# A two-stage start rebuilt: two padded images, statistics one image ahead, constants in the same stage, and a pixel table of two pixels a row

## The chip, the cores and the metric

The kernel runs on one core of a Trainium2 chip. The metric is the time of one execution on the device, in microseconds, the lower the better. Profiled executions are read with the same unit; one of them is one execution, and its own time stands beside the median of plain runs.

## What is computed

The program takes an image batch x of 4 images, 128 channels, 64 x 64 pixels, through two layers. Layer 0 adds a deformable 3 x 3 convolution of the group-normalised images. Layer 1 is attention with 16 heads of 8 channels and a small feed-forward part, and then a layer of 64 experts. Only layer 0 matters for the change:

```python
x = x + conv(group_norm(x))            # 32 groups of 4 channels

om = conv3x3(x, offset_w) + offset_b   # 27 channels: 9 taps of (dy, dx) and 9 masks
pos_y = clip(base_y + inner_y + off_y, 0, h + 1);  y1 = floor(pos_y);  lh = pos_y - y1
pos_x = clip(base_x + inner_x + off_x, 0, w + 1);  x1 = floor(pos_x);  lw = pos_x - x1
v1, v2 = pad_x[n, y1, x1],     pad_x[n, y1, x1 + 1]
v3, v4 = pad_x[n, y1 + 1, x1], pad_x[n, y1 + 1, x1 + 1]
value = ((1-lh)*(1-lw)*v1 + (1-lh)*lw*v2 + lh*(1-lw)*v3 + lh*lw*v4) * sigmoid(mask)
out = einsum('nhwkc,ock->nohw', value, dcn_w)
```

So each output pixel reads, for each of its 9 taps, the four pixels around a position that is computed from the data, weighs them, and multiplies the 9 x 128 values with a matrix.

## The kernel before

The program is a row of stages, each a block of its own with a program for each engine, and all engines meet between blocks. `build` calls `stage_constants` (L1859), `stage_offsets` (L123), `stage_conv_first`, `stage_main`, `stage_ffn_last` and `stage_experts`. Order inside a stage is written out by hand with semaphores.

`stage_constants` loads nine constants (identity, image rows, angles, the convolution's matrix and others) with nine transfers from SyncE's queue (L1866); VectorE then makes a half-precision copy of the identity (L1873) and the cosine of one of them (L1874, helper lines L109 to L120). Nothing else runs meanwhile.

`stage_offsets` prepares, for each of the 4 images, the positions and weights of all taps, and a table in device memory from which later stages gather. It goes over the images one after the other. SyncE first loads two images (`x_ch`, L158, 2 MB each), then four constants (L160), then writes zeros over the edges of the table (L165) and waits for these. VectorE clears one padded image `xpad` and the PSUM tiles (L182 to L185), waits for the four constants, and then per image (two slots in a loop of two turns):

- statistics: 8 BATCH_NORM_STATS over the image (L194), their aggregate, and, through two small TensorE matmuls with `gmat` (L271) that average over 4 channels, mean and variance of each group; an inverse square root in 11 small steps (L98 to L103);
- the normalised image is written into the interior of `xpad` (L208), after the transposes of the image before have read it; then TensorE runs the offsets' convolution (L279): 2 halves x 9 taps x 4 bands of 8 rows, the four bands in different columns of the array; each matmul stands in the trace as two, so 144 an image;
- ScalarE copies the two halves out with their bias (L255), TensorE turns them (L286), VectorE copies them into `om` (L217);
- VectorE computes clipped positions, their floors, the index of the row in the table (L221 to L233) and, after a sigmoid by ScalarE (L262), the four weights of each tap (L236 to L243);
- meanwhile TensorE transposes all 36 blocks of 128 pixels of `xpad` (L296) in 9 groups of 4, ScalarE copies each group into `pix` (L260), and when all 9 are there SyncE writes `pix` to the table four times (L175).

The table's row for a pixel holds four pixels side by side, 4 x 128 numbers or 2 KB: the pixel, its right neighbour, the one below, and that one's right neighbour. Each of the four writes puts the same 2.36 MB, shifted, in another quarter of the rows. SyncE's queue also carries the load of image b + 2 (L170), which waits until image b has been normalised, and stands ahead of image b's table writes. At the end of the stage SyncE waits for all writes.

The next stage (`stage_conv_first`) copies weights and indices of a tile of 128 pixels (L405, L407), and GpSimd gathers one 2 KB row for each of the 128 pixels and each tap (L382). The attention stage gathers the same way in its background (L553).

Of the kernel before, what the change touches and what calls it, by code (L numbers as in the profile page):

```python
# [24 lines left out]
CORNERS = (0, 1, PADW, PADW + 1)  # L25
# [97 lines left out]
def stage_offsets(nc, d, r, stack):  # L123
# [8 lines left out]
    xpad = sb("xpad", [P, PADPIX])  # L132
    zero = sb("zero", [P, 4 * P])
# [9 lines left out]
    consts, x_read, edges = sem("c1_consts"), sem("x_read"), sem("edges")  # L143
# [5 lines left out]
    sig, summed = sem("sig"), sem("summed")  # L149
    interior = xpad[:, 0:PADW * (SIDE + 2)].rearrange("p (y x) -> p y x", x=PADW)  # L150
    DVE_STEPS = 36
# [3 lines left out]
    @block.sync  # L155
    def _(sp):
        for b in range(SLOTS):
            sp.dma_start(x_ch[b][:], d.x[b]).then_inc(x_loaded[b], 16)  # L158
        for dst, src in ((offw, d.offw), (offb, d.offb), (base, d.base), (gmat, d.gmat)):
            sp.dma_start(dst[:], src).then_inc(consts, 16)  # L160

        sp.wait_ge(init, 1)
        for i in range(IMAGES):
            for row in (i * TROWS, (i + 1) * TROWS - P):
                sp.dma_start(d.table[row:row + P, :], zero[:]).then_inc(edges, 16)  # L165
        sp.wait_ge(edges, 2 * IMAGES * 16)
        for b in range(IMAGES):
            if b + SLOTS < IMAGES:
                sp.wait_ge(x_read, b + 1)
                sp.dma_start(x_ch[b % SLOTS][:], d.x[b + SLOTS]).then_inc(x_loaded[b % SLOTS], 16)  # L170
            sp.wait_ge(tr_free, (b + 1) * GROUPS)
            for c, off in enumerate(CORNERS):
                row = b * TROWS + MARGIN - off
                dst = d.table[row:row + PADPIX, c * P:(c + 1) * P]
                sp.dma_start(dst.rearrange("(i p) c -> p i c", p=P), pix[b % SLOTS][:]).then_inc(tables[b % SLOTS], 16)  # L175
        for s in range(SLOTS):
            sp.wait_ge(tables[s], IMAGES // SLOTS * 64)

    @block.vector
    def _(dve):  # L180
        v = nc.vector
        v.memset(zero[:], 0.0).then_inc(init, 1)  # L182
        v.memset(xpad[:], 0.0).then_inc(init, 1)
        for h in range(2):
            v.memset(ps_conv[h][:], 0.0).then_inc(init, 1)  # L185
        dve.wait_ge(init, 4)
        dve.wait_ge(consts, 64)
        with dve.Fori(0, IMAGES // SLOTS) as i:
            for s in range(SLOTS):
                b = i * SLOTS + s  # L190
                st = Steps(dve, dv, b * DVE_STEPS)
                dve.wait_ge(x_loaded[s], (i + 1) * 16)
                for j in range(8):
                    last = v.bn_stats(bn[:, j, :], x_ch[s][:, j * 512:(j + 1) * 512])  # L194
                st.link(last)
                dve.sem_inc(summed, 1)
                st.link(v.bn_aggr(agg[:], bn[:].rearrange("p a b -> p (a b)")))
                v.tensor_copy(gs[:, 0:1], agg[:, 0:1]).then_inc(stat_ready, 1)
                dve.wait_ge(group_ready, 2 * b + 1)
                st.link(v.tensor_copy(gs[:, 1:2], ps_g[:, 0:1]))  # L200
                st.link(v.tensor_tensor(gs[:, 2:3], agg[:, 0:1], gs[:, 1:2], ALU.subtract))
                st.link(v.tensor_tensor(gs[:, 2:3], gs[:, 2:3], gs[:, 2:3], ALU.mult))
                v.tensor_tensor(gs[:, 3:4], gs[:, 2:3], agg[:, 1:2], ALU.add).then_inc(stat_ready, 1)
                dve.wait_ge(group_ready, 2 * b + 2)
                st.link(v.tensor_scalar(gs[:, 4:5], ps_g[:, 1:2], 1e-5, None, ALU.add))
                rsqrt(nc, st, gs[:, 5:6], gs[:, 4:5], gs[:, 6:7], gs[:, 7:8])
                dve.wait_ge(tr_full, b * GROUPS)
                v.tensor_scalar(interior[:, 1:SIDE + 1, 1:SIDE + 1], x_ch[s][:].rearrange("p (y x) -> p y x", x=SIDE),  # L208
                                gs[:, 1:2], gs[:, 5:6], ALU.subtract, ALU.mult).then_inc(padded, 1)
                dve.wait_ge(padded, b + 1)  # L210
                dve.sem_inc(x_read, 1)
                for h in range(2):
                    dve.wait_ge(om_full, 2 * b + h + 1)

                    src = ps_om[:, h, :].rearrange("p (t j c) -> p j t c", t=4, c=32)[:, :, :, 0:OUTS]
                    dst = om[:, 16 * h:16 * h + 16, :].rearrange("p (j t) c -> p j t c", t=4)
                    v.tensor_copy(dst, src).then_inc(om_read, 1)  # L217
                dve.wait_ge(om_read, 2 * b + 2)
                py, px, fy, fx, t0, mask = [q[:] for q in pos]
                for q, axis in ((py, 0), (px, 1)):  # L220
                    st.link(v.tensor_tensor(q, om[:, :, axis:18:2], base[:, axis], ALU.add))  # L221
                    st.link(v.tensor_scalar(q, q, 0.0, SIDE + 1.0, ALU.max, ALU.min))
                for q, f in ((py, fy), (px, fx)):

                    st.link(v.tensor_scalar(f, q, MAGIC, MAGIC, ALU.add, ALU.subtract))
                    st.link(v.tensor_tensor(t0, f, q, ALU.is_gt))
                    st.link(v.tensor_tensor(f, f, t0, ALU.subtract))
                    st.link(v.tensor_tensor(q, q, f, ALU.subtract))
                flat = lambda q: q.rearrange("p t k -> p (t k)")
                st.link(v.scalar_tensor_tensor(out=t0, in0=fy, scalar=float(PADW), in1=fx, op0=ALU.mult, op1=ALU.add))  # L230
                idx = r.idx[:, bass.ds(b * (TILES * TAPS), TILES * TAPS)]

                st.link(v.tensor_scalar(idx, flat(t0), r.image_row[:, bass.ds(b, 1)], None, ALU.add))  # L233
                dve.wait_ge(sig, b + 1)
                wt = r.wts[:, bass.ds(b * TILES, TILES)]
                st.link(v.tensor_scalar(fy, py, -1.0, 1.0, ALU.mult, ALU.add))  # L236
                st.link(v.tensor_tensor(fy, fy, mask, ALU.mult))
                st.link(v.tensor_tensor(py, py, mask, ALU.mult))
                v.tensor_tensor(wt[:, :, :, 1], fy, px, ALU.mult)
                v.tensor_tensor(wt[:, :, :, 3], py, px, ALU.mult)  # L240
                st.link(v.tensor_scalar(fx, px, -1.0, 1.0, ALU.mult, ALU.add))
                v.tensor_tensor(wt[:, :, :, 0], fy, fx, ALU.mult)
                st.link(v.tensor_tensor(wt[:, :, :, 2], py, fx, ALU.mult))  # L243
                assert st.n == DVE_STEPS, st.n

    @block.scalar
    def _(act):
        act.wait_ge(consts, 64)
        with act.Fori(0, IMAGES // SLOTS) as i:
            for s in range(SLOTS):  # L250
                b = i * SLOTS + s
                for h in range(2):
                    act.wait_ge(conv_full, 2 * b + h + 1)
                    act.wait_ge(om_full, 2 * b)
                    nc.scalar.activation(om_ch[h][:], ps_conv[h][:], ACT.Identity, bias=offb[:]).then_inc(conv_read, 1)  # L255
                for g in range(GROUPS):
                    act.wait_ge(tr_full, b * GROUPS + g + 1)
                    if g == 0:
                        act.wait_ge(tables[s], i * 64)
                    nc.scalar.copy(pix[s][:, 4 * g:4 * g + 4, :].rearrange("p a c -> p (a c)"), ps_t[:, g % 2, :]).then_inc(tr_free, 1)  # L260
                act.wait_ge(om_read, 2 * b + 2)
                nc.scalar.activation(pos[5][:], om[:, :, 2 * TAPS:], ACT.Sigmoid).then_inc(sig, 1)  # L262

    @block.tensor
    def _(pe):
        pe.wait_ge(consts, 64)
        pe.wait_ge(init, 4)
        with pe.Fori(0, IMAGES) as b:
            for k, col in ((0, 0), (1, 3)):
                pe.wait_ge(stat_ready, 2 * b + k + 1)  # L270
                nc.tensor.matmul(ps_g[:, k:k + 1], gmat[:], gs[:, col:col + 1], start=True, stop=True).then_inc(group_ready, 1)  # L271
            pe.wait_ge(padded, b + 1)
            pe.wait_ge(conv_read, 2 * b)
            for h in range(2):
                for k in range(TAPS):
                    ky, kx = divmod(k, 3)
                    for j in range(4):
                        y = 8 * (4 * h + j) + ky
                        last = nc.tensor.matmul(ps_conv[h][32 * j:32 * j + OUTS, :], offw[:, k, :], interior[:, y:y + 8, kx:kx + SIDE],  # L279
                                                start=(k == 0), stop=(k == TAPS - 1))  # L280
                last.then_inc(conv_full, 1)
            for h in range(2):
                pe.wait_ge(conv_read, 2 * b + h + 1)
                pe.wait_ge(om_read, 2 * b)
# [3 lines left out]
            for g in range(GROUPS):  # L288

                if g >= 2:  # L290
                    pe.wait_ge(tr_free, b * GROUPS + g - 1)
                elif g == 0:
                    pe.wait_ge(tr_free, b * GROUPS)
# [1592 lines left out]
```

## Time and profile before

| what | value |
|---|---|
| time, median of 3 runs | 8842.83 us (8822.09 to 8852.32) |
| time of the profiled execution | 8853.85 us |
| its span in the profile | 8852.0 us |
| ScalarE busy, share of the span | 7662.0 us, 87% |
| TensorE busy, share of the span | 7474.6 us, 84% |
| VectorE busy, share of the span | 3784.7 us, 43% |
| TensorE's granted clock, mean | 0.947 of full speed |
| bytes moved by DMA | 491.61 MB, 56 GB/s on average |

Engines stand by their short names: PE is TensorE's matmul and PEld its weight load, DVE VectorE, ACT ScalarE, POOL GpSimd, SP SyncE, and a q behind a name is the engine's own sequence of waits and DMA issues. Times are microseconds from the start of the span. "x8" counts the instructions of a row; the number in brackets at the end of a row is the idle time of the engine ahead of it, and behind the arrow stands what ended it; "issue" there means that the profile shows nothing that it waited for. Matmuls overlap, so TensorE's busy time is not its time at peak. The granted clock is a share of 2.4 GHz and has two levels, 1.00 and 0.50.

### The profile page before, as it was taken

The numbers are of one execution on the slowest core, as the hardware profiler recorded it, in microseconds if no ns is written. First come the engines' busy times: TensorE is split into PE (matmuls) and PEld (weight loads), VectorE is DVE, ScalarE is ACT, GpSimd is POOL, SyncE is SP. The second block draws the span as 40 slices with busy tenths as digits, with TensorE's granted clock in tenths as the row PEclk, the third lists the DMA queues.
The fourth block names the chain that finished last, engine by engine and source line by source line (L and its number), as shares of the span: only waits on it lengthen the run. The fifth ranks groups of instructions, "written<-read, shape, count | busy, mean of one in ns | idle before, by whom it ended". The sixth has DMA issues, their size and how long they took to land. (4 is left out here: it accounts for less than half of the span.)

```text
span 8852.0 us, 171835 instructions
## 1 busy us (share of the span) xinstructions
PE 7474.6 (84%) x59195; PEld 2106.3 (24%) x59195; DVE 3784.7 (43%) x14439; ACT 7662.0 (87%) x6205; POOL 1124.4 (13%) x1165
## 2 busy tenths in 40 slices
PE   4354989998999999999999999999998888888836
PEld 1343222222222222222222222222222121212223
DVE  4566333333334544554555445554542232314342
ACT  1222999999999999999999999999999999998832
POOL 0553111111111111111111111111100000000000
PEclk8676999999999999999999999999999999999967
DMA  6553111111111111111111111111100000000026
GB/s 210 167 152 103 50 49 50 48 49 47 47 47 49 49 51 52 51 52 48 51 46 51 52 53 50 50 51 48 45 11 9 7 9 7 9 5 13 13 82 190
DMA packets 514918, 491.61 MB, mean 56 GB/s; under 512 B 228057, under 2 KB 417177, under 8 KB 513570
## 3 DMA queue, kind: packets, MB, share of 16 engines
q0 software_dynamic: 92880, 304.42, 11.6%
q1 hardware_dynamic: 421202, 176.26, 7.6%
q8 instruction: 498, 8.16, 0.4%
q14 instruction: 338, 2.77, 0.1%
HBM read 398.77 MB, written 81.79 MB: 54 GB/s over the span
## 5 line engine op out<-in xcount | busy, mean ns | idle before, releaser
L921 ACT ACTIVATE e<-sc 128x1536 f32<-128x1536 f32 x5376 | 7280.8, 1678 | 177.3 <-PE sc L852 171.1
L871 PE MATMUL acc<-e,v_cur 128*9 128x512 f32 x32256 | 4329.8, 601 | 9.8 <-DVE acc_sb L803 9.8
L852 PE MATMUL sc<-b_unit,a_cur 32*128 32x512 f16 x16384 | 2183.2, 388 | 627.1 <-ACT e L921 569.1
L852 PEld LDWEIGHTS sc<-b_unit,a_cur 32*128 32x128 f16 x16384 | 538.7, 91 | 4555.0 <-ACT e L921 4143.3
L553 POOL DMA_INDIRECT corners<-table,idx_st x873 | 836.9, 959 | 4781.6 <-ACT e L921 4685.0
L871 PEld LDWEIGHTS acc<-e,v_cur 128*9 128x9 f32 x32256 | 486.0, 88 | 964.4 <-issue 953.0
L577 DVE SCALAR_TENSOR_TENSOR val<-corners,w_st,val 128x128 f32<-128x128 f32 x2619 | 711.1, 344 | 1.8
L803 DVE COPY acc_sb<-acc 128x512 f32<-128x512 f32 x129 | 89.2, 691 | 1371.2 <-PE acc L871 1350.6
L500 PE MATMUL cf_ps_t<-ident,cf_val 128*128 128x128 f32 x1152 | 173.9, 311 | 267.6 <-DVE cf_val L421 154.6
L475 ACT COPY cf_val_t<-cf_ps_t 128x512 f32<-128x512 f32 (+1 forms) x96 | 44.3, 479 | 393.0 <-PE cf_ps_t L500 281.1
L382 POOL DMA_INDIRECT cf_corners<-table,cf_idx x288 | 287.2, 997 | 462.8 <-DVE cf_idx L407 235.9
L591 DVE COPY val_t<-misc 128x512 f32<-128x512 f32 (+1 forms) x288 | 160.7, 558 | 432.1 <-PE misc L624 430.9
L632 PE MATMUL misc<-dcnw,val_t 128*128 128x128 f32 x1728 | 243.8, 286 | 0.0
L500 PEld LDWEIGHTS cf_ps_t<-ident,cf_val 128*128 128x128 f32 x1152 | 162.5, 224 | 277.4 <-issue 272.0
L632 PEld LDWEIGHTS misc<-dcnw,val_t 128*128 128x128 f32 x1728 | 207.3, 191 | 43.5 <-issue 43.5
L814 DVE RECIPROCAL rs<-misc 128x16 f32<-128x16 f32 x129 | 33.0, 256 | 390.2 <-PE misc L825 389.8
L754 DVE COPY a_next<-misc 128x1024 f16<-128x1024 f16 (+1 forms) x64 | 44.2, 691 | 353.7 <-PE misc L766 349.1
L600 DVE TENSOR_TENSOR t_out<-misc,xt 128x128 f32<-128x128 f32 x96 | 28.0, 291 | 379.8 <-PE misc L632 379.8
L575 DVE TENSOR_SCALAR val<-corners,w_st 128x128 f32<-128x128 f32 x873 | 180.0, 281 | 12.5 <-DVE ctx_t L816 12.2
L1017 DVE TENSOR_SCALAR val_t<-misc 128x512 f32<-128x512 f32 x96 | 66.4, 691 | 254.6 <-PE misc L1052 254.6
L421 DVE SCALAR_TENSOR_TENSOR cf_val<-cf_corners,cf_w,cf_val 128x128 f32<-128x128 f32 x576 | 157.3, 345 | 41.1 <-issue 18.8
L921 ACT ACTIVATE e_tail<-sc 128x1024 f32<-128x1024 f32 x128 | 173.6, 1356 | 0.0
(345 smaller groups left out, 4687.1 us busy)
## 6 DMA issues: line engine op xcount, KB each, us to landing
table<-pix SPq DMA_DIRECT2D x16, 2304.0 KB, 18.4
ew<-in_ew SPq DMA_DIRECT2D x16, 1024.0 KB, 8.0
ew<-in_ew SPq DMA_DIRECT2D x64, 256.0 KB, 6.6
corners<-table,idx_st POOLq DMA_INDIRECT x873
x_ch<-in_x SPq DMA_DIRECT2D x4, 2048.0 KB, 11.0
qn<-q SPq DMA_DIRECT2D x64, 128.0 KB
ctx<-ctx_t SPq DMA_DIRECT2D x128, 64.0 KB, 1.8
out<-xn_ch SPq DMA_DIRECT2D x32, 256.0 KB, 2.1
```

Of the source, the lines that this page charges most:

```text
L382: pool.indirect_dma_start(corners[j][:, k, :], None, d.table, bass.IndirectOffsetOnAxis(idx_st[j][:, k:k + 1], 0)).then_inc(gathered[j], 16)
L421: last = v.scalar_tensor_tensor(out=dst, in0=src, scalar=wt, in1=dst, op0=ALU.mult, op1=ALU.add)
L500: last = nc.tensor.matmul(ps_t[at % 2][:, (k - g0) * P:(k - g0 + 1) * P], val[j % 2][c][:, k, :], r.ident[:], start=(c == 0), stop=(c == 1))
L553: pool.indirect_dma_start(self.corners[s][:, k, :], None, self.d.table, bass.IndirectOffsetOnAxis(self.idx_st[s][:, k:k + 1], 0)).then_inc ...
L575: last = v.tensor_scalar(val[:, k, :], src, wt, None, ALU.mult)
L577: last = v.scalar_tensor_tensor(out=val[:, k, :], in0=src, scalar=wt, in1=val[:, k, :], op0=ALU.mult, op1=ALU.add)
L591: m.dve_give(v.tensor_copy(self.val_t[:, g0 * P:g1 * P], m.bank[:, 0:(g1 - g0) * P]))
L632: last = self.nc.tensor.matmul(m.bank[:, 0:P], self.val_t[:, k * P:(k + 1) * P], self.r.dcnw[:, k, :], start=(k == 0), stop=(k == TAPS - 1))
L803: self.nc.vector.tensor_copy(self.acc_sb[:], self.acc[:]).then_inc(self.acc_read, 1)
L852: last = self.nc.tensor.matmul(self.sc[k % self.SC][:, i, :], self.a[rows, t * P:(t + 1) * P], self.bst[u % 2][rows, :], start=True, stop= ...
L871: last = self.nc.tensor.matmul(self.acc[32 * h:32 * h + self.E1, :], self.v[:, t, h, :], self.e_of(j)[:, i, :], start=(t == 0), stop=(t == ...
L921: self.nc.scalar.activation(self.e_of(j)[:], self.sc[k % self.SC][:, 0:width, :], ACT.Exp, scale=1.0 / HD ** 0.5).then_inc(self.exp_done, 1)
```

## The change

- `stage_constants` goes. Its nine loads are issued by SyncE in the offsets stage, behind the first image and the four small constants and ahead of the second image; its VectorE instructions come between the statistics of the first and of the second image. TensorE waits for the nine loads ahead of its first transposes.
- There are two padded images, both cleared at the start. VectorE runs `normalise(b + 1)` (statistics and padding) ahead of `indices(b)` (positions and weights). TensorE's two group matmuls for image b + 1 stand in the second half of image b's convolution, behind its first and its fourth tap.
- A row of the table holds two pixels: the pixel and the one below. The gather sees the table as a column of single numbers, starts at 256 times the row and takes 512 numbers, so it reads a row and the next one, which are the pixel, the one below, the right neighbour and that one's below. The order of the four weights follows, and the index is multiplied by 256. Each image is written twice instead of four times.
- The loops over images are written out, with constants in the waits.

```diff
-CORNERS = (0, 1, PADW, PADW + 1)
+BELOW = (0, PADW)
...
-    xpad = sb("xpad", [P, PADPIX])
-    zero = sb("zero", [P, 4 * P])
+    xpad = [sb(f"xpad{s}", [P, PADPIX]) for s in range(SLOTS)]
+    zero = sb("zero", [P, 2 * P])
...
     def _(sp):
-        for b in range(SLOTS):
-            sp.dma_start(x_ch[b][:], d.x[b]).then_inc(x_loaded[b], 16)
-        for dst, src in ((offw, d.offw), (offb, d.offb), (base, d.base), (gmat, d.gmat)):
+        sp.dma_start(x_ch[0][:], d.x[0]).then_inc(x_loaded[0], 16)
+        for dst, src in ((gmat, d.gmat), (offw, d.offw), (offb, d.offb), (base, d.base)):
             sp.dma_start(dst[:], src).then_inc(consts, 16)
+        for place, name in zip(places, SHARED):
+            sp.dma_start(place[:], d.shared[name]).then_inc(shared, 16)
+        sp.dma_start(x_ch[1][:], d.x[1]).then_inc(x_loaded[1], 16)
...
-            for c, off in enumerate(CORNERS):
+            for c, off in enumerate(BELOW):
                 row = b * TROWS + MARGIN - off
-                dst = d.table[row:row + PADPIX, c * P:(c + 1) * P]
+                dst = d.rows[row:row + PADPIX, c * P:(c + 1) * P]
...
+        def normalise(b):
+            s = b % SLOTS
+            dve.wait_ge(x_loaded[s], (b // SLOTS + 1) * 16)
...
+            if b >= SLOTS:
+                dve.wait_ge(tr_full, (b - 1) * GROUPS)
...
-                st.link(v.tensor_scalar(idx, flat(t0), r.image_row[:, bass.ds(b, 1)], None, ALU.add))
+            st.link(v.tensor_scalar(idx, flat(t0), 2.0 * P, r.image_row[:, b:b + 1], ALU.mult, ALU.add))
...
-                v.tensor_tensor(wt[:, :, :, 1], fy, px, ALU.mult)
+            v.tensor_tensor(wt[:, :, :, 2], fy, px, ALU.mult)
...
+        normalise(0)
+        dve.wait_ge(shared, 16 * len(places))
+        st.link(v.tensor_copy(r.ident16[:], r.ident[:]))
+        cosine(nc, st, r.cos_ry[:], *(q[:] for q in scratch))
         dve.wait_ge(consts, 64)
+        for b in range(IMAGES):
+            if b + 1 < IMAGES:
+                normalise(b + 1)
+            indices(b)
...
     def _(pe):
+        def group(b, k):
+            pe.wait_ge(stat_ready, 2 * b + k + 1)
+            col = (0, 3)[k]
+            nc.tensor.matmul(ps_g[:, k:k + 1], gmat[:], gs[:, col:col + 1], start=True, stop=True).then_inc(group_ready, 1)
+
         pe.wait_ge(consts, 64)
-        pe.wait_ge(init, 4)
-        with pe.Fori(0, IMAGES) as b:
-            for k, col in ((0, 0), (1, 3)):
-                pe.wait_ge(stat_ready, 2 * b + k + 1)
-                nc.tensor.matmul(ps_g[:, k:k + 1], gmat[:], gs[:, col:col + 1], start=True, stop=True).then_inc(group_ready, 1)
+        pe.wait_ge(init, 5)
+        for k in range(2):
+            group(0, k)
+        for b in range(IMAGES):
             pe.wait_ge(padded, b + 1)
...
                         last = nc.tensor.matmul(...)
+                    if h == 1 and k in (0, 3) and b + 1 < IMAGES:
+                        group(b + 1, k // 3)
                 last.then_inc(conv_full, 1)
+            if b == 0:
+                pe.wait_ge(shared, 16 * len(places))
...
-        self.table = inner("table", (IMAGES * TROWS, 4 * P))
+        self.rows = inner("table", (IMAGES * TROWS, 2 * P))
+
+        self.table = self.rows.rearrange("r (c o) -> (r c) o", o=1)
...
-        "image_row": rep(np.arange(IMAGES) * TROWS + MARGIN).astype(np.float32),
+        "image_row": rep((np.arange(IMAGES) * TROWS + MARGIN) * 2 * P).astype(np.float32),
...
-            stage_constants(nc, d, r, body)
```

## Rows read from the trace of the kernel before

**Rows 1.** The page: the span, and one of its costliest groups of instructions.
```profile
span 8852.0 us, 171835 instructions
...
L921 ACT ACTIVATE e<-sc 128x1536 f32<-128x1536 f32 x5376 | 7280.8, 1678 | 177.3 <-PE sc L852 171.1
```

**Rows 2.** Stretches: length, busy time of each engine, granted clock, DMA share, GB/s.
```profile
0.00:12.70 12.70, 0.00 (x0) 0.00 (x0) 2.74 (x16) 0.00 (x0) 0.20 (x4) 1.00 0.38 116
12.70:28.70 16.00, 0.00 (x0) 0.00 (x0) 5.35 (x4) 0.04 (x1) 0.00 (x0) 1.00 0.91 329
...
73.50:86.00 12.50, 1.18 (x4) 1.00 (x4) 10.31 (x27) 0.00 (x0) 0.00 (x0) 0.50 0.96 286
205.30:235.20 29.90, 0.00 (x0) 0.00 (x0) 0.00 (x0) 0.00 (x0) 0.00 (x0) 0.50 0.92 279
```

**Rows 3.** Waits, 0 to 236: who for whom, us in total, times, longest.
```profile
DVE om L217 <- PE ps_om L286: 76.3, 8, 19.1
...
PE ps_g L271 <- DVE gs L198: 70.4, 4, 34.3
...
DVE bn L194 <- DMA gmat<-in_gmat: 9.4, 1, 9.4
```

**Rows 4.** Instructions in order of time, first image: start, length, engine, line, operation.
```profile
0.76 0.39 SPq L1866 DMA_DIRECT2D ident<-in_ident  x1
...
12.94 0.48 DVE L182 MEMSET zero<- 128x512 f32 x1 [0.67 <-PEq L1859]
14.34 3.90 DVE L183 MEMSET xpad<- 128x4608 f32 x1 [0.91 <-issue]
...
28.72 4.85 DVE L194 BATCH_NORM_STATS2 bn<-x_ch 128x6 f32<-128x512 f32 x8 [9.35 <-DMA gmat<-in_gmat]
...
41.49 18.06 PE L279 MATMUL ps_conv<-xpad,offw 128*27 128x512 f32 x144 [5.16 <-DVE xpad L208]
...
67.50 23.22 SPq L175 DMA_DIRECT2D table<-pix  x4
...
69.36 0.31 DVE L236 TENSOR_SCALAR pos<-pos 128x288 f32<-128x288 f32 x1 [1.33 <-ACT pos L262]
```

**Rows 5.** Instructions in order of time, second image.
```profile
73.50 4.84 DVE L194 BATCH_NORM_STATS2 bn<-x_ch 128x6 f32<-128x512 f32 x8
...
79.11 0.59 PE L271 MATMUL ps_g<-gs,gmat 128*128 128x1 f32 x2 [12.25 <-DVE gs L198]
...
80.53 0.59 PE L271 MATMUL ps_g<-gs,gmat 128*128 128x1 f32 x2 [0.83 <-DVE gs L203]
...
86.03 17.96 PE L279 MATMUL ps_conv<-xpad,offw 128*27 128x512 f32 x144 [4.92 <-DVE xpad L208]
...
92.66 0.11 PEld L279 LDWEIGHTS ps_conv<-xpad,offw 128*27 128x27 f32 x4 [0.32 <-issue]
...
105.50 0.61 DVE L217 COPY om<-ps_om 128x432 f32<-128x432 f32 x1 [0.28 <-PE ps_om L286]
...
115.96 0.67 DVE L243 TENSOR_TENSOR wts<-pos 128x288 f32 x1
```

**Rows 6.** Instructions in order of time, last image and the next stage's first.
```profile
174.57 18.08 PE L279 MATMUL ps_conv<-xpad,offw 128*27 128x512 f32 x144 [4.92 <-DVE xpad L208]
...
235.24 0.18 DVE L405 COPY cf_w<-wts 128x36 f32<-128x36 f32 x1 [29.97 <-PEq L1840]
```

**Rows 7.** Stretches, as in rows 2: transposes, and a convolution's start.
```profile
65.00:67.00 2.00, 1.67 (x12) 1.12 (x12) 1.84 (x5) 1.49 (x4) 0.00 (x0) 1.00 0.00 0
86.00:88.00 2.00, 1.97 (x12) 0.56 (x16) 0.00 (x0) 0.00 (x0) 0.00 (x0) 0.50 0.95 290
```

**Rows 8.** The line of the next stage's gathers, and what GpSimd waited for.
```profile
L382 POOL DMA_INDIRECT cf_corners<-table,cf_idx x288: 940/946/1294, 236.4 to 749.3; - x144
...
  DVE cf_val L419: 104.0, 19
...
  DVE cf_stat L82: 42.9, 7
```

More of the change, by code:

```diff
@@ L164, in _ @@
             for row in (i * TROWS, (i + 1) * TROWS - P):
-                sp.dma_start(d.table[row:row + P, :], zero[:]).then_inc(edges, 16)
+                sp.dma_start(d.rows[row:row + P, :], zero[:]).then_inc(edges, 16)
         sp.wait_ge(edges, 2 * IMAGES * 16)
@@ L181, in _ @@
         v = nc.vector
+        st = Steps(dve, dv)
         v.memset(zero[:], 0.0).then_inc(init, 1)
-        v.memset(xpad[:], 0.0).then_inc(init, 1)
+        for s in range(SLOTS):
+            v.memset(xpad[s][:], 0.0).then_inc(init, 1)
         for h in range(2):
             v.memset(ps_conv[h][:], 0.0).then_inc(init, 1)
-        dve.wait_ge(init, 4)
-        dve.wait_ge(consts, 64)
[L188 to L231, printed above, removed]
-                st.link(v.tensor_scalar(idx, flat(t0), r.image_row[:, bass.ds(b, 1)], None, ALU.add))
[L234 to L238, printed above, removed]
-                v.tensor_tensor(wt[:, :, :, 1], fy, px, ALU.mult)
[L240 to L244, printed above, removed]
@@ L248, in _ @@
         act.wait_ge(consts, 64)
[L249 to L253, printed above, removed]
-                    act.wait_ge(om_full, 2 * b)
[L255 to L262, printed above, removed]
+        for b in range(IMAGES):
+            s = b % SLOTS
+            for h in range(2):
+                act.wait_ge(conv_full, 2 * b + h + 1)
+                if b:
+                    act.wait_ge(om_full, 2 * b)
+                nc.scalar.activation(om_ch[h][:], ps_conv[h][:], ACT.Identity, bias=offb[:]).then_inc(conv_read, 1)
+            for g in range(GROUPS):
+                act.wait_ge(tr_full, b * GROUPS + g + 1)
+                if g == 0 and b >= SLOTS:
+                    act.wait_ge(tables[s], b // SLOTS * 32)
+                nc.scalar.copy(pix[s][:, 4 * g:4 * g + 4, :].rearrange("p a c -> p (a c)"), ps_t[:, g % 2, :]).then_inc(tr_free, 1)
+            act.wait_ge(om_read, 2 * b + 2)
+            if b:
+                act.wait_ge(wts_ready, b)
+            nc.scalar.activation(pos[5][:], om[:, :, 2 * TAPS:], ACT.Sigmoid).then_inc(sig, 1)
```

90 lines of the change are left out of this document (61 added, 29 removed).

## The prediction, made before the change was run

> **What bounds the kernel now.** I read the page first, then the offsets stage by stretches, its waits, and its instructions in order of time. The page [rows 1] shows ScalarE with the exponentials of the attention stage busy 7280.8 of 8852.0 us: nothing of the change touches that, so all it can win lies ahead, in the constants and offsets stages, which end where the next stage's first copy starts, at 235.24 [rows 6]. The stretches [rows 2] show five different limits in these 235 us: loads of constants with one engine finishing them (0 to 12.7), loads of images and zeroing of table edges at 329 GB/s (12.7 to 28.7), a statistics chain in which TensorE does 1.18 us in 12.5 us (73.5 to 86.0, once an image), TensorE's convolution, and at the end 29.9 us in which no engine works and the queue writes the table at 279 GB/s. The waits [rows 3] name the same: TensorE waits 70.4 us for VectorE's statistics in four waits, VectorE waits 76.3 us for TensorE's offsets in eight. One works while the other rests; nothing overlaps between images. The four images' convolutions start at 41.49, 86.03, 129.72 and 174.57 [rows 4 to 6] (the third, of the same form, has no row there), 44.4 us apart, and table writes start 7.95 us after a convolution's end (41.49 + 18.06 = 59.55, then 67.50 [rows 4]). Four table writes take about 34 us, less than 44.4, so only the last image's writes are exposed.
>
> **The start.** The constants block with its barrier goes: the first image load is issued where the first constant is now, about 0.8 instead of 12.77. VectorE now has two padded images to clear. From the first memset at 0.9: 0.25 for the smaller zero tile (half of 0.48), a gap of 0.91 as before, twice 3.90 [rows 4], two PSUM clears of 0.5: 10.9 us. One 2 MB image lands 8 us after its issue (2.1 MB at the 329 GB/s of [rows 2] and a start-up), so the memsets and not the load decide, and statistics begin at 10.9 instead of 28.72. VectorE no longer waits for the constants there (9.4 us [rows 3]); TensorE does, and theirs (0.47 MB queued right behind the first image) land near 12, ahead of the first group matmul at 16.5. From the start of statistics to the first convolution is 12.77 us (28.72 to 41.49 [rows 4]): first convolution at 23.7. Saved: 17.8. The moved cosine chain (16 instructions, 2.74 us [rows 2], 3.3 with what lies between them) is issued by VectorE behind that, while TensorE convolves, so it delays only the next image's statistics, to 27.0. The second image's load is now behind nine constants (1.5 MB): 6.1 MB in all at 329 GB/s end at about 21 to 24, before 27.0; if it came 2 us after that, TensorE would still not wait, as below.
>
> **One image.** Let t be the start of statistics for the next image. In [rows 5] the first group matmul comes 5.61 after t (73.50 to 79.11). Now it stands in the second half of the current convolution. The second group matmul followed 1.42 later (80.53); now three taps of the convolution lie between. At full clock a set of four weight loads and their matmuls takes 0.43 (0.11 and 0.32 [rows 5]), two of these make a tap, so 0.86 a tap: 5.61 + 0.59 + 2.58 = 8.78. From there to the padded image are 5.50 (80.53 to 86.03): t + 14.3. TensorE finishes the convolution after five more taps: 8.78 + 0.59 + 4.30 = t + 13.7. VectorE's second copy of the offsets comes 1.51 after a convolution's end (103.99 to 105.50), t + 15.2, after the padding, and 11.13 later (105.50 to 116.63) the weights are done: t + 26.3, the next t. TensorE's own work for an image is 7.35 of transposes and 15.5 of convolution (36 times 0.43, without a cold start) with two group matmuls, 24 us: so **VectorE sets the pace, 26.3 us an image instead of 44.4**, and TensorE waits in the middle of its convolution, for the statistics, 2.5 to 3.6 us. That wait is the new one, and half a convolution, the offsets' turn and the transposes are queued behind it.
>
> In order: first convolution 23.7, its half (18.06 - 9 x 0.86 = 10.3) and one tap to 34.9, statistics ready at 27.0 + 5.6 = 32.6, no wait; second group matmul 38.1, convolution ends 43.0, offsets copied from 44.5, weights done at 44.5 + 11.13 + 1.33 (VectorE's wait for the first sigmoid [rows 4]) = 57.0. Second t 57.0, convolution ends 70.7; third t 83.3, convolution ends 97.0; transposes to 104.4; the last convolution has no group matmuls and starts warm, 15.5, to 119.9; its tables are issued 7.95 later, at 127.8. The fourth image's load is issued behind the first two table writes (50.9): 6.8 MB, landed by about 77, needed at 83.3. The writes to the two-pixel table are halved: per image 2 x 2.36 MB, 17 us at 279 GB/s, so each image's are done before the next image's begin 27 us later. The last two end at 127.8 + 16.9 + 0.9 (the 0.9 is what four writes, from 174.57 + 18.08 + 7.95 = 200.6 to 235.24 [rows 6], take over 9.44 MB at 279 GB/s): **145.6 instead of 235.24, 89.6 us less.** By parts: start 17.8, three image periods 133.1 to 80.7 (52.4), last convolution warm 2.6, last writes 16.9.
>
> **What follows the stage.** The gathers read 512 elements of 4 bytes as before, at a start counted in elements; the wider run is two neighbouring rows. The weights' order changes, with the same instructions; the index instruction has two operations in place of one, costed at zero, being one pass over the same 288 elements a partition. No row shows a gather with this view of the table, so its cost is bounded: at one end nothing, the same bytes; at the other, runs of 1 KB instead of 2 KB, twice as many, taking GpSimd twice 946 ns [rows 8]. I take zero, since bytes and the index per partition are those of the row. A gain there is possible if overlapping reads are cheaper; the queue carried 286 GB/s in [rows 2] and gathers ask for 262 KB each 1.25 us, 210 GB/s, so it isn't what limits: at most a few us.
>
> **Clock.** TensorE's granted clock stays at 1.00 through the transposes (65 to 67 [rows 7]) and is 0.50, its 1.2 GHz level, when a convolution starts after the statistics chain (86 to 88), in which TensorE idled for 12 us. So in my order the second to fourth convolutions start warm. The page "TensorE: Matmul & The Clock Gate" of the Trainium skill, section "Part 4: PE-mode transpose", says that transposes don't count as busy for this clock; by that rule all convolutions would start cold, and the sum would lose 2.6 us for the last one (the others have TensorE waiting anyway). The row at 65 to 67 speaks against it. What the new waits of 2.5 to 3.6 us do is not shown by a row of equal length. If the clock fell in each, three taps cost 2.6 more on VectorE's loop and five taps 4.3 more before the offsets, twice, and the last convolution 2.6: 16 us at most. I take zero, nearer to the short waits in the transposes.
>
> **Unrolled loops.** Every image now has its own code. The price of an engine held up with nothing to wait for is VectorE's 0.91 us ahead of a memset [rows 4]. Ten of those in the stage would be 9 us; I take zero, since the later instructions of the same first pass follow each other without a gap.
>
> **Sum.** The profiled execution took 8853.85 us (span 8852.0): minus 89.6 is 8764. The median of the runs shown, 8842.83, lies 11 lower; the same 89.6 off it gives **8753**. The three runs spread over 30 us (8822 to 8852), so a median can be off by some 10 for that alone.
>
> **Rivals.**
> (1) *The gather gets dearer, and the kernel slower.* 288 gathers feed the stage after, and GpSimd waits there for VectorE 104.0 + 42.9 us [rows 8], say 155 with the small waits. If each gather takes 946 ns more, 272 us are added, 155 of them possibly in these waits: 117 to 272 on top, less 89.6: 8870 to 9025. It decides from (89.6 + 155) / 288 = 0.85 us a gather upwards at the latest, from 0.31 where no wait absorbs it. For it: the table's row is now 1 KB, and a gather crosses rows. Against it: the destination row is still 2 KB in one piece. I give it 5%. Much further in the same direction goes a rule of the Trainium skill, "DMA: Bandwidth & Descriptors", section "Rules for kernel authors": a non-contiguous last dimension becomes one descriptor an element; the new view's last dimension is one element. By that rule a gather would be 128 x 512 pieces; estimated at the price of the table writes' 512-byte pieces (286 GB/s), that is 117 us a gather and over 30 ms more for the 288. The 512 numbers are neighbours, so I give it 1%.
> (2) *Stalls take back a part*: the clock falls in every wait (16) and code or loads come late (9): 89.6 - 25 = 65 gained, 8778. 12%.
> (3) *The writes stay the limit*: if a write of the table took as long as two now, the last image would still need 34 us and the writes 34 a period, over VectorE's 26.3: end at 50.9 + 4 x 34 = 187, 48 us gained, 8795. Against it: the share of the queue was 0.96 at 286 GB/s with pieces of 512 bytes [rows 2], which stay 512. 4%.
>
> **Chances and range.** Forecast 78%. 0.3% of the time, about what a measurement of this kernel can tell from no change, is 26.5 us; rivals 2 and 3 are still faster than that. Faster 0.91, same 0.03 (several losses together), slower 0.06. The range takes in the clock, the late starts and the spread of runs, and at the fast end 10 us more than the sum: 8732 to 8793.
>
> **To see in the changed profile.** The first convolution at 23.7; later ones 27 to 28 apart; TensorE waiting for the statistics copy of VectorE in three convolutions, none in the first; VectorE hardly waiting for the offsets; the clock at 1.00 from the second convolution on; last table writes issued at 128, the next stage's first copy at 146; gathers of 946 ns; and the rest, 8617 us, unchanged. Wrong would be a gather over 1.2 us, a stage end after 175, or a rest that grew by over 25 us.

## The result, and the profile after

The changed kernel takes 8701.92 us (median of 8 runs, 8693.12 to 8723.37) against 8846.14 us of the kernel before in the same session (median of 8, 8822.09 to 8855.29): a ratio of 0.9844, with an interval of 0.983 to 0.9858, some 144 us less. The prediction said 8753, 90 us less, and its range ended at 8732: the direction was right and the size was not.

The first reading is where these lie. Four starts, read from the instructions in order of time, cut the spans of the two profiled executions, 148.7 us apart, into the same parts:

| part | before, us | after, us | less, us |
|---|---|---|---|
| start to the first gather of the next stage (constants and offsets) | 236.41 | 149.81 | 86.60 |
| first gather to the first exponential | 615.4 | 612.6 | 2.8 |
| first exponential to the last (the attention stage) | 7551.1 | 7490.8 | 60.3 |
| last exponential to the end of the span | 449.2 | 450.1 | -0.9 |
| span | 8852.0 | 8703.3 | 148.7 |

The stages that the change touches gained what was forecast, within 3 us. The other 60 us come from a stage in which the change edits no line (only its background gathers read the new table). On the page of the changed kernel the same group as in [rows 1] shows it: the exponentials are as long as before, but ScalarE waits for TensorE's scores 117.2 us in place of 171.1.

```profile
span 8703.3 us, 171523 instructions
...
L946 ACT ACTIVATE e<-sc 128x1536 f32<-128x1536 f32 x5376 | 7277.6, 1681 | 120.2 <-PE sc L877 117.2
```

**The offsets stage.** Instructions of the changed kernel in order of time, all engines, as in [rows 4 to 6]:

```profile
6.87 3.90 DVE L188 MEMSET xpad<- 128x4608 f32 x1 [0.91 <-issue]
...
11.93 4.84 DVE L197 BATCH_NORM_STATS2 bn<-x_ch 128x6 f32<-128x512 f32 x8
...
24.31 11.29 PE L301 MATMUL ps_conv<-xpad,offw 128*27 128x512 f32 x80 [4.82 <-DVE xpad L211]
...
35.54 0.38 PE L286 MATMUL ps_g<-gs,gmat 128*128 128x1 f32 x2
...
35.85 2.78 PE L301 MATMUL ps_conv<-xpad,offw 128*27 128x512 f32 x24
...
38.56 0.38 PE L286 MATMUL ps_g<-gs,gmat 128*128 128x1 f32 x2
...
50.52 8.79 PE L301 MATMUL ps_conv<-xpad,offw 128*27 128x512 f32 x80
...
57.20 4.85 DVE L197 BATCH_NORM_STATS2 bn<-x_ch 128x6 f32<-128x512 f32 x8
...
62.69 0.38 PE L286 MATMUL ps_g<-gs,gmat 128*128 128x1 f32 x2 [3.38 <-DVE gs L200]
...
63.01 4.47 PE L301 MATMUL ps_conv<-xpad,offw 128*27 128x512 f32 x24
...
84.63 4.84 DVE L197 BATCH_NORM_STATS2 bn<-x_ch 128x6 f32<-128x512 f32 x8
...
90.13 0.38 PE L286 MATMUL ps_g<-gs,gmat 128*128 128x1 f32 x2 [1.96 <-DVE gs L200]
...
130.35 6.79 SPq L178 DMA_DIRECT2D table<-pix  x2
...
148.64 0.18 DVE L430 COPY cf_w<-wts 128x36 f32<-128x36 f32 x1 [13.94 <-PEq L1866]
```

Statistics start at 11.93 and the first convolution at 24.31 (41.49 before). The statistics of the following images start at 57.20 and 84.63, so an image now costs 27.4 us. In the first convolution the group matmuls find their data ready; in the second and third TensorE waits 3.38 and 1.96 us for them. The last table writes are issued at 130.35 and the next stage begins at 148.64 (235.24 before). The waits of the stage, 0 to 150, against [rows 3]: VectorE waited 76.3 us for the offsets and now 13.0, of which 11.1 are the last image, when it has no further statistics to do; TensorE waited 70.4 us for the statistics and now 22.9, of which 17.5 are the start.

```profile
PE ps_g L286 <- DVE gs L200: 22.9, 3, 17.5
...
DVE om L222 <- PE ps_om L313: 13.0, 7, 11.1
```

Stretches of the changed kernel around the wait in the second convolution, then behind the wait in the third (columns as in [rows 2]; the granted clock is the third number from the end):

```profile
50.60:59.30 8.70, 8.70 (x80) 2.30 (x80) 7.05 (x15) 3.02 (x4) 0.00 (x0) 1.00 0.85 237
59.30:62.70 3.40, 0.02 (x4) 0.01 (x1) 3.27 (x7) 0.00 (x0) 0.00 (x0) 1.00 1.03 282
62.70:64.70 2.00, 2.00 (x14) 0.76 (x18) 0.63 (x4) 0.00 (x0) 0.00 (x0) 0.71 1.05 290
64.70:66.70 2.00, 2.00 (x12) 0.41 (x8) 0.00 (x0) 0.00 (x0) 0.00 (x0) 0.50 1.05 290
66.70:72.00 5.30, 5.30 (x50) 1.44 (x42) 3.75 (x13) 0.00 (x0) 0.00 (x0) 0.98 1.03 349
...
90.10:92.10 2.00, 1.97 (x14) 0.86 (x18) 0.63 (x4) 0.00 (x0) 0.00 (x0) 0.69 1.04 291
92.10:94.10 2.00, 2.00 (x12) 0.41 (x8) 0.00 (x0) 0.00 (x0) 0.00 (x0) 0.50 1.05 288
```

The convolution starts at 1.00, directly behind the transposes. The clock is still 1.00 in the wait itself and falls to 0.50, its 1.2 GHz level, after TensorE has resumed; the three taps up to the second group matmul take 4.47 us in place of the 2.78 of the first convolution (63.01 against 35.85 above). The third convolution repeats it, behind a wait of 1.96 us. That is 1.7 us an image, twice, on the way of the statistics.

**The gathers** of the next stage, their line with the times of the shortest, median and longest, and what GpSimd waited for, against [rows 8]: 946 ns as before. Over the whole span the queue of the indirect gathers carries 92880 packets and 304.42 MB in both kernels, so a gather is cut into as many pieces as before.

```profile
L407 POOL DMA_INDIRECT cf_corners<-table,cf_idx x288: 940/946/1360, 149.8 to 658.8; - x144
...
  DVE cf_val L444: 103.7, 19
...
  DVE cf_stat L82: 39.1, 7
```

**The attention stage.** It works through 16 groups of 344 exponentials, in written-out loops. Groups 5 to 12 are eight turns of one such loop, which returns to its start seven times. Here is the third of these returns in the kernel before, TensorE in order of time, then ScalarE:

```profile
4126.97 0.60 PE L871 MATMUL acc<-e_tail,v_cur 128*9 128x512 f32 x2
4129.88 0.38 PE L852 MATMUL sc<-b_unit,a_cur 32*128 32x512 f16 x1 [2.31 <-issue]
4133.11 1.00 PE L852 MATMUL sc<-b_unit,a_cur 32*128 32x512 f16 x5 [2.85 <-issue]
```
```profile
4126.72 1.45 ACT L921 ACTIVATE e<-sc 128x1536 f32<-128x1536 f32 x1 [0.64 <-PE sc L852]
4133.83 4.14 ACT L921 ACTIVATE e<-sc 128x1536 f32<-128x1536 f32 x3 [5.67 <-PE sc L852]
```

TensorE stands still twice, 2.31 and 2.85 us, with nothing in the profile to wait for, and ScalarE waits 5.67 us for scores. All seven returns show it, 34.8 us of standstill together. Two queues carry instructions; on the larger one blocks of 16 KB come at 4125.70 and 4125.94, just ahead of the return, and one at 4130.46, as the second standstill began. The DMA view of 4125 to 4127, then of 4127.5 to 4133.2:

```profile
q8 instruction: 2, 0.03, 10.6%
```
```profile
q8 instruction: 1, 0.02, 1.4%
```

The same return in the changed kernel, TensorE: no such standstill.

```profile
4017.14 0.60 PE L896 MATMUL acc<-e_tail,v_cur 128*9 128x512 f32 x2
4018.91 0.61 PE L877 MATMUL sc<-b_unit,a_cur 32*128 32x512 f16 x6 [1.17 <-ACT e L946]
4020.51 1.05 PE L896 MATMUL acc<-e,v_cur 128*9 128x512 f32 x8 [0.99 <-DVE acc_sb L828]
```

There blocks come on that queue at 4007.60, 4016.16 and 4019.48: one just ahead of the return in place of two. The Trainium skill, "Advanced Engine Details and Errata", section "ISA Cache", says that instructions are cached in lines of 16 KB, 256 instructions each; the size of the transfers agrees with the 16 KB. Written out, the offsets stage has more instructions on TensorE: counted in the programs, 933 lie ahead of the attention stage's part before, 2075 after. The attention stage's own code is the same, but by this count it begins 165 instructions into a block of 256 before (933 - 3 x 256) and 27 into one after (2075 - 8 x 256).

### The profile page after: what moved, and what is told of

Its sections match the earlier page's. It is cut to its first block and busy times, and to the rows that moved or that the text cites. A ratio compares the mean times of both kernels' runs of the same rounds, so it can differ in the third digit from the quotient of the medians.

```text
span 8703.3 us, 171523 instructions
## 1 busy us (share of the span) xinstructions
PE 7423.1 (85%) x59195; PEld 2087.6 (24%) x59195; DVE 3789.8 (44%) x14440; ACT 7656.4 (88%) x6203; POOL 1123.8 (13%) x1165
## 3 DMA queue, kind: packets, MB, share of 16 engines
q0 software_dynamic: 92880, 304.42, 11.7%
## 5 line engine op out<-in xcount | busy, mean ns | idle before, releaser
L946 ACT ACTIVATE e<-sc 128x1536 f32<-128x1536 f32 x5376 | 7277.6, 1681 | 120.2 <-PE sc L877 117.2
L896 PE MATMUL acc<-e,v_cur 128*9 128x512 f32 x32256 | 4309.8, 598 | 17.2 <-DVE acc_sb L828 17.1
L500 ACT COPY cf_val_t<-cf_ps_t 128x512 f32<-128x512 f32 (+1 forms) x96 | 44.4, 478 | 390.4 <-PE cf_ps_t L525 265.1
```

The lines of the kernel that those rows point to most:

```text
L896: last = self.nc.tensor.matmul(self.acc[32 * h:32 * h + self.E1, :], self.v[:, t, h, :], self.e_of(j)[:, i, :], start=(t == 0), stop=(t == ...
L946: self.nc.scalar.activation(self.e_of(j)[:], self.sc[k % self.SC][:, 0:width, :], ACT.Exp, scale=1.0 / HD ** 0.5).then_inc(self.exp_done, 1)
```

## The experiments

Theory 1 says two things: the stage's gain comes from running VectorE one image ahead, and the attention stage's gain comes only from where the loop's code lies in the 16 KB blocks. Theory 2 is that the smaller table or the earlier start makes the attention stage faster. Within the stage the rivals are that the second padded image or the table alone does the work. What an experiment did is read from the parts of its span, as in the table above. The median is of plain runs, each beside runs of the kernel before in its own session (medians 8845.58 to 8853.98); the parts are those of one profiled execution:

| kernel | median, us | first gather | to the first exponential | attention |
|---|---|---|---|---|
| before | 8846.14 | 236.41 | 615.4 | 7551.1 |
| after | 8701.92 | 149.81 | 612.6 | 7490.8 |
| before_pe118 | 8798.16 | 235.20 | 622.2 | 7495.1 |
| after_pe138 | 8774.86 | 151.79 | 629.8 | 7527.5 |
| after_pe64 | 8716.18 | 146.88 | 624.9 | 7490.1 |
| after_pe200 | 8729.73 | 161.09 | 624.7 | 7481.5 |
| after_pe256 | 8717.18 | 166.90 | 610.9 | 7483.6 |
| after_pe394 | 8811.19 | 191.07 | 617.2 | 7559.4 |
| before_two | 8832.58 | 217.69 | 611.2 | 7555.1 |
| after_four | 8742.52 | 189.67 | 615.6 | 7484.2 |
| after_inturn | 8744.27 | 198.59 | 610.4 | 7488.5 |

**Moving TensorE's code and nothing else.** Spare semaphore increments on TensorE, which nobody waits for, after the last transposes of the stage. 138 of them bring the changed kernel's loop to the place of before (27 + 138 = 165), 118 bring the old kernel's to the place of after (165 + 118 = 283, which is 256 + 27).

```diff
+        for _ in range(138):
+            pe.sem_inc(spare, 1)
```

> The changed kernel with 138 semaphore increments on TensorE behind its last transposes of the offsets stage, where it waits for the table writes anyway, so that its loops of the attention stage lie 138 instructions further on. A turn of that loop has some 7,700 TensorE instructions and 30 transfers of instructions of 16 KB, so about 256 instructions a transfer; by my count of the instructions ahead, 138 put the loop where the kernel before has it, modulo 256. Theory 1 (the 60 us beyond the stage come from where the loop's code lies): the attention stage's six middle turns are again about 11 us longer each, ScalarE idles 7 us at each loop turn and 14 in each turn, the stage's start stays at 149, time 8702 + 60 = 8760. Theory 2 (they come from the table or from the time at which the stage starts): nothing changes, 8702.

> The kernel before with 118 semaphore increments on TensorE behind its last transposes of the offsets stage: by my count its attention loops then lie where the changed kernel has them, modulo 256 instructions. Theory 1 (place of the code): the offsets stage still ends at 235, the six turns last 463 to 467 us instead of 474 to 477, time 8846 - 60 = 8786. Theory 2 (table, or start of the stage): 8846.

> The changed kernel with 64 increments in the same place, a position between the two. Theory 1: the time depends on the position, somewhere between 8695 and 8760, and which it is shows in ScalarE's idle time at the loop turns. Theory 2: 8702.

> The changed kernel with 200 increments in the same place, a position behind that of the kernel before. Theory 1: between 8695 and 8760, by ScalarE's idle time at the loop turns. Theory 2: 8702.

The old kernel with 118 spare instructions, which do no work, is 0.9942 of itself (interval 0.9924 to 0.996) and its attention stage takes 7495.1 us. Its table, its offsets stage, its start and the code of the other engines are those of before, so neither the table nor the start is needed for the gain. The changed kernel with 138 gives back about half of the whole gain: 0.9922 of before (0.9901 to 0.9943) in place of 0.9844. Its attention stage is 36.7 us longer than in the changed kernel, where I had expected 60, and the part ahead of it 17.2 us longer, which I had not expected. With 64 and 200, places 91 and 227, the stage stays fast (ratios 0.985 and 0.9866). ScalarE's and TensorE's waits between 3400 and 5800 (who for whom, us, times, longest), first before, then before_pe118, then after_pe138:

```profile
ACT e L921 <- PE sc L852: 62.4, 57, 5.7
...
PE sc L852 <- issue: 22.6, 9, 2.9
```
```profile
ACT e L923 <- PE sc L854: 17.1, 38, 1.2
```
```profile
ACT e L948 <- PE sc L879: 33.3, 38, 5.0
...
PE sc L879 <- issue: 15.8, 6, 3.2
```

In before_pe118 TensorE's group of waits for "issue" is gone and ScalarE waits 45 us less in these 2400 us; in after_pe138 both came back, but not in full.

**A whole block further.** If the place within a block decides, 256 more instructions must change nothing, and 138 + 256 must stall again.

```diff
+        for _ in range(256):      # 394 in after_pe394
+            pe.sem_inc(spare, 1)
```

> The changed kernel with 256 spare instructions on TensorE after the stage's last transposes, so that all later code of TensorE lies a whole 16 KB transfer's worth (if 64 bytes each) further on than in the changed kernel. Theory 1 (the attention loop's stalls go by where its code lies within the 16 KB transfers): the turns are those of the changed kernel, without the two stalls, and the attention stage is as long as there. The spare instructions themselves hold TensorE's queue past the last writes (200 of them moved the first gather from 149.8 to 161.1), so the first gather comes at about 164 to 166, and the time is about 8718 to 8732. Rival (it is the number of instructions that went ahead, or the spare instructions as such, that brought the stalls with 138): the turns stall at least as with 138, and the time is 8775 or more.

> The changed kernel with 394 (138 and 256) spare instructions at the same place: later code lies as with 138 of them, a whole transfer further on. Theory 1: the two stalls of 1.6 to 3.2 us at each turn of the attention loop come back, some 45 us in all over the attention stage as with 138; the first gather some 8 us later than with 256; so about 50 us slower than the kernel with 256. Rival (no period in the code's place): no stalls, and only the 8 us of the spare instructions more than with 256.

So it is. With 256 the attention stage takes 7483.6 us, with 394 it takes 7559.4: 75.8 us more, where I had expected 45, and 8.3 more than even the kernel before. The same waits, after_pe256 and then after_pe394:

```profile
ACT e L948 <- PE sc L879: 18.2, 39, 1.4
```
```profile
ACT e L948 <- PE sc L879: 65.0, 61, 5.6
...
PE sc L879 <- issue: 23.9, 10, 2.6
```

By the spans after_pe394 is 106.1 us longer than after_pe256: these 75.8, 24.2 by which the first gather is later (the spare instructions' own time, where I had expected 8), and 6.3 between the two.

The times of the 16 KB blocks split the kernels in the same way, at each of the seven returns. In the four kernels with the loop at place 165 (before, before_two below, after_pe138, after_pe394) two blocks begin in the last 3 us of the turn, at most 1.2 us apart. TensorE goes on 1.5 to 2.3 us after the second has landed, issues one matmul of scores, stands still again, and goes on 1.2 to 1.6 us after the next block has landed. In the other seven kernels one block comes there, TensorE goes on 1.5 to 1.7 us after it has landed, and there is no second standstill. By these times the standstills are waits for instructions.

**The table alone, on the old kernel.** The two-pixel table, its two writes an image, the gather by element and the order of the weights; nothing else.

```diff
-CORNERS = (0, 1, PADW, PADW + 1)
+BELOW = (0, PADW)
...
-            for c, off in enumerate(CORNERS):
+            for c, off in enumerate(BELOW):
...
-                st.link(v.tensor_scalar(idx, flat(t0), r.image_row[:, bass.ds(b, 1)], None, ALU.add))
+                st.link(v.tensor_scalar(idx, flat(t0), 2.0 * P, r.image_row[:, bass.ds(b, 1)], ALU.mult, ALU.add))
```

> The kernel before with one part of the change, the table of two pixels a row (two writes of the table per image in place of four, gathers by element offset). Theory 1 (the stage's gain is from the order of VectorE's work; the attention stage's gain is from where TensorE's loop lies): the images stay 44.4 us apart, only the last image's four writes of 34 us in all become two of 17, so the first gather comes at about 219 instead of 236.4; TensorE's program is not changed by an instruction, so the stalls at the turns of the attention loop stay (ScalarE waits 57 times, 62 us, for the scores between 3400 and 5800) and the time falls by some 17 us, to about 8835. Theory 2 (the smaller table makes the attention stage faster): also the turns lose their stalls, and the time falls by some 75 us, to about 8780.

The first gather comes at 217.69, 18.7 us earlier (2.3 of them because the last convolution ends at 190.38 in place of 192.65), and the attention stage is not faster (7555.1): theory 2 falls here too. As a whole it is too small to tell from no change (0.9987, 0.997 to 1.0004).

**The change without its table.**

```diff
-BELOW = (0, PADW)
+CORNERS = (0, 1, PADW, PADW + 1)
```

> The changed kernel with the table of four pixels a row again. Theory 1: an image's writes take 34 us of the queue, more than the 26.3 us of VectorE, and the load of the second pair's images lies behind them, so the pace becomes the writes'; the first gather at about 196 instead of 149.8, 46 us later. TensorE's program is the same, so the attention stage keeps its gain of 60 us: about 8750. Theory 2: the stalls come back too, about 8810. A third, that the writes are hidden: first gather at about 167 (the last image's two more writes alone), about 8720.

The first gather comes at 189.67, 39.9 us later than in the changed kernel, and the whole is 0.9895 of before (0.9859 to 0.9931), some 41 us slower than the changed kernel. Stretches of this kernel show the writes as the limit: from 82 to 177 the DMA engines are full, at 287 to 311 GB/s, while from 150 on no engine has anything left to do.

```profile
82.00:120.00 38.00, 27.54 (x216) 10.57 (x212) 23.00 (x55) 6.63 (x12) 0.00 (x0) 0.87 1.06 311
120.00:150.00 30.00, 16.67 (x144) 7.57 (x136) 10.69 (x25) 6.62 (x12) 0.00 (x0) 0.84 1.05 288
150.00:177.00 27.00, 0.00 (x0) 0.00 (x0) 0.00 (x0) 0.00 (x0) 0.00 (x0) 0.50 1.05 287
```

So the table was worth 18.7 us at most to the old order, where only the last image's writes were exposed, and 39.9 us to the new one, in which four writes an image would have set the pace.

**The change without running ahead.** Two padded images and the small table stay; VectorE does an image's indices ahead of the next one's statistics, and the group matmuls stand at the start of an image.

```diff
-            if b + 1 < IMAGES:
-                normalise(b + 1)
             indices(b)
+            if b + 1 < IMAGES:
+                normalise(b + 1)
...
+            for k in range(2):
+                group(b, k)
...
-                    if h == 1 and k in (0, 3) and b + 1 < IMAGES:
-                        group(b + 1, k // 3)
```

> The changed kernel with the old order within an image: indices of an image ahead of the next image's statistics, and the statistics' matmuls at the start of an image instead of within the one before. Theory 1: VectorE's and TensorE's work again run in turn, so images come 44 us apart as before: convolutions at 24, 69, 113, 157, first gather at about 202 instead of 149.8, 52 us later; two paddings and the smaller table then are worth only the start (17) and the last writes (17). TensorE has the same number of instructions, so the attention stage keeps its gain: about 8755. Rival: two padded images alone are enough, as VectorE could still run ahead while TensorE convolves; first gather within 10 us of 150, time within 10 us of 8702. For all three, the stage of the first convolution has been seen to vary by up to 17 us with TensorE's program, so 17 us is what a single one of these sums can be off by.

Two padded images and the small table do next to nothing for the period. TensorE in order of time, convolutions at 24.32, 68.13, 110.84 and 152.74:

```profile
24.32 17.85 PE L301 MATMUL ps_conv<-xpad,offw 128*27 128x512 f32 x144 [4.82 <-DVE xpad L211]
...
61.30 0.59 PE L286 MATMUL ps_g<-gs,gmat 128*128 128x1 f32 x2 [11.90 <-DVE gs L200]
...
68.13 18.13 PE L301 MATMUL ps_conv<-xpad,offw 128*27 128x512 f32 x144 [4.82 <-DVE xpad L211]
...
152.74 18.55 PE L301 MATMUL ps_conv<-xpad,offw 128*27 128x512 f32 x144 [4.82 <-DVE xpad L211]
```

A period is 42.8 us on average (44.4 before), TensorE waits 11.90 us for the statistics again and the convolutions take 17.3 to 18.6 us again. The first gather is 48.8 us later than in the changed kernel, and the time 8744.27 (0.9898, 0.9861 to 0.9935): more than half of the stage's 86.6 us hangs on the order of VectorE's work and the place of the two group matmuls, which were moved together.

## Why the prediction was wrong

It failed in **What bounds the kernel now**, in the sentence that nothing of the change touches the attention stage, so that all it can win lies ahead. **Sum** rests on that, with a rest of 8617 us unchanged, and **Unrolled loops** too: there I took the written-out loops at zero and priced them only by ten small starts in the stage; I did not ask what more instructions do to the place of the code behind them. In place of zero the attention stage gained 60.3 us, and the runs show by what: with the old offsets stage, 118 instructions that do nothing gain the old kernel 56.0 us of attention (7551.1 - 7495.1). It is a gain of place and not of the change: 138 other instructions would have taken 36.7 us of it away. With the rest unchanged the stage's 86.6 us alone would have given 8760, inside the range. The row was there to be asked: [rows 1] has 171.1 us of waiting for scores, in the stage that bounds the kernel, and I read past it because the change didn't touch that line. The last bound that I named as wrong, a rest that grows by over 25 us, has only one side; it shrank by 62.

By the other steps:

- **The start**: first convolution 24.31 for 23.7. The 0.91 us ahead of a memset came twice where I had counted it once (the row at 6.87 above is the second), so the statistics start at 11.93 for 10.9; from there to the convolution it took 12.38 us for 12.77, which leaves 0.6. The moved cosine chain lies beside the first convolution, as worked out: the next statistics start at 27.70 and no wait follows.
- **One image**: statistics at 57.20 and 84.63 for 57.0 and 83.3; the period is 27.4 for 26.3; TensorE's waits are 3.38 and 1.96 us for 2.5 to 3.6. "To see" names three convolutions with that wait and none in the first; only three have group matmuls at all, so by the step's own order it is two, and two it was.
- **Clock**: I took zero for the new waits, and zero was wrong; the price was 1.7 us on the three taps in each of the second and third convolution (4.47 against 2.78), inside the bound of 2.6 that stands there; "at 1.00 from the second convolution on" did not hold for these stretches. The five later taps kept their 4.50, and the last convolution ran at 1.00 in 15.67 us. That convolutions start warm behind transposes held: the clock was 1.00 at 50.60 to 59.30. The rule of the Trainium skill that transposes don't count as busy in the same way ("TensorE: Matmul & The Clock Gate", "Part 4: PE-mode transpose") does not show in this trace; by it this stretch would have started at 0.50.
- **Stage end**: 148.64 for 145.6, 86.6 us less for 89.6. Of the 3.0 us, 2.5 are there when the last writes are issued (130.35 for 127.8), 0.2 of them when the third image's statistics start (57.20 for 57.0) and the rest behind the clock's two falls, and 0.5 are in the writes (18.3 us for 17.8). The gain of the halved last writes, 16.9 by the sum, was about 16.4 in before_two: its 18.7 without the 2.3 of the earlier convolutions.
- **What follows the stage**: the gathers are at 946 ns, and the wait for values is 103.7 for 104.0. Rival 1 falls, with both of its prices. By the rule of the Trainium skill, "DMA: Bandwidth & Descriptors", section "Rules for kernel authors", as the rival applied it, a gather would have become 128 x 512 pieces; the trace has the 92880 packets of before, and 512 neighbouring numbers cost what one row cost. Of rival 2 the clock's part came, with 3.4 us in place of 16. Rival 3 falls for the two-pixel table, and after_four shows that it is the case for the four-pixel one.

**What stays open.** The runs show that the loop stalls at place 165 and not at 27, 91 and 227, and the times of the blocks that it waits for instructions there. That the loop's first instructions then lie across the end of a block fits the one matmul between the two standstills, but is not shown. The loss at place 165 was 60.3, 36.7 and 75.8 us, each against its neighbour and from one execution (the profiled one of after_pe138 is the fastest of its four, 8759.64 to 8794.51). Part of it is a second loss, which begins some 29 us ahead of the return shown: in the kernel before TensorE works there at half its clock for 13.6 us, in the changed kernel for about a quarter of that (0.87 on average). Stretches of before and after, about the same distance ahead of their returns:

```profile
4098.00:4111.60 13.60, 13.60 (x61) 4.57 (x54) 1.38 (x2) 9.15 (x7) 1.65 (x2) 0.50 0.07 20
```
```profile
3987.00:4000.60 13.60, 12.02 (x88) 3.34 (x86) 4.52 (x16) 13.13 (x10) 1.88 (x2) 0.87 0.17 54
```

ScalarE is busy 9.15 us in place of 13.13, so one such stretch costs some 4 us. The attention stage of before has seven of them, that of after_pe394 eight, that of after_pe138 one. By this estimate before should be 24 us behind after_pe138 and after_pe394 28; measured are 23.6 and 31.9. The standstills at the seven returns come to 34.8, 32.5 and 33.6 us in before, after_pe138 and after_pe394, so the sizes differ by the clock and hardly by them. What lowers the clock there no run shows. And the part between the first gather and the first exponential varies between 610.4 and 629.8 us among all these kernels, not by the place in the block alone (629.8 at place 165 with 138 spare instructions, 617.2 with 394).

## What to carry to other kernels

An edit that changes the number of an engine's instructions moves all its later code, and a long loop behind it can gain or lose by that: here 60 us of a result of some 144 us, from a stage in which no line had changed. Before a result is put down to an edit, cut the span into stages and compare each; where an untouched stage moved, add idle instructions to the old kernel, or to the new one, and see whether the difference follows them. Within the stage, the period went from 44.4 to 27.4 us by letting one engine work one image ahead, and the second buffer and the smaller table without that left it at 42.8; the smaller table was worth twice as much once the period was short.

## What had not been expected of the hardware

- At the return of a long loop TensorE stood still 2.31 and 2.85 us where two 16 KB blocks of instructions came just ahead of the return, and not where one came; 118 idle instructions earlier in the program, which move the loop's code, change the kernel's time by 0.58%.
- Behind waits of 3.38 and 1.96 us between matmuls the granted clock fell to 0.50, for some 3.4 us by the stretches shown, and it fell after the work had resumed, not in the wait.
- Idle instructions are not free where an engine's queue ends a stage: 394 semaphore increments on TensorE moved the first gather from 149.81 to 191.07, of which the last 138 took 24.2 us, 0.18 us each on average.
